# Decoder layer on eight cores: the gate's exponential on GpSimd as a power of e, and another order of two waits at the first Gelu of a group

**Profiler page.** How to read it: one execution, slowest core, us unless ns; L and a number is a source line. 1 busy time by engine, 2 the same in 40 slices (tenths; PEclk the granted TensorE clock), 3 DMA queues, 4 the chain that set the end, 5 groups by cost and what they waited for, 6 DMA issues and landing times.

```text
span 370.9 us, 8508 instructions; the slowest of 8 cores (360.5 to 370.9 us)
## 1 busy us (share of the span) xinstructions
PE 331.2 (89%) x2864; PEld 297.6 (80%) x2864; DVE 238.8 (64%) x981; ACT 214.1 (58%) x703; POOL 119.9 (32%) x129
## 2 busy tenths in 40 slices
PE   0278699999899999999899999998998998999994
PEld 0277589897897879889788999997887887888894
DVE  1566577675756597576677754857466768876734
ACT  2345366683667277566736985566459645964400
POOL 2233122431234233442412533532333553262112
PEclk9869969999999999999999999999998999999679
DMA  7967764656320124242011042150000000000000
GB/s 180 279 205 168 222 201 141 180 179 153 108 69 1 58 79 134 83 135 58 3 59 57 31 139 63 40 161 0 2 2 1 2 3 1 30 2 1 30 0 28
DMA packets 20055, 30.45 MB, mean 82 GB/s; under 512 B 2230, under 2 KB 9910, under 8 KB 20014
## 3 DMA queue, kind: packets, MB, share of 16 engines
q1 hardware_dynamic: 20014, 29.93, 27.6%
HBM read 19.96 MB, written 9.96 MB: 81 GB/s over the span
## 4 chain that ended last, share of the span: by engine, by line
PE 63%; issue 9%; DVE 7%; DMA 7%; ACT 5%; POOL 5%; SPq 3%; DVEq 0%; POOLq 0%
PE ps_f L544 10%; PE ps_f L545 9%; PE ps_f L546 9%; PE ps_t L747 7%; PE ps_s L732 7%; PE ps_mo L589 4%; DMA vx<-in_wk 4%; PE ps_mo L575 3%; POOL prob L1282 3%; PE ps_av L770 3%; ACT prob L871 3%; PE ps_av L776 3%; PE ps_f L630 2%; DMA bias<-bias_scratch 2%; PE ps_s L575 2%
## 5 line engine op out<-in xcount | busy, mean ns | idle before, releaser
L871 ACT ACTIVATE prob<-prob,low 128x128 f32<-128x128 f32 x256 | 99.7, 391 | 66.5 <-DVE low L1182 66.1
L1282 POOL TENSOR_TENSOR prob<-prob,inv 128x512 f32<-128x512 f32 x64 | 67.9, 1061 | 166.3 <-DVE inv L1191 166.2
L1202 DVE COPY prob_t<-ps_t 128x512 f32<-128x512 f32 x64 | 43.9, 686 | 27.1 <-PE ps_t L747 26.8
L871 ACT ACTIVATION_READ_ACCUMULATOR prob<-prob,low 128x1 f32 x256 | 47.9, 187 | 0.0
L747 PE MATMUL ps_t<-const,prob 128*128 128x128 f32 x256 | 41.5, 285 | 5.1 <-POOL prob L1282 4.5
L1182 DVE CUSTOM_DVE_ANT_0 prob<-ps_s,bias 128x128 f32<-128x128 f32 x128 | 29.5, 286 | 15.5 <-PE ps_s L732 9.9
L747 PEld LDWEIGHTS ps_t<-const,prob 128*128 128x128 f32 x256 | 28.5, 142 | 13.1 <-POOL prob L1282 9.1
L1182 DVE CUSTOM_DVE_ANT_0 prob<-ps_s,const 128x128 f32<-128x128 f32 x128 | 29.3, 285 | 5.0 <-PE ps_s L732 4.9
L589 PE MATMUL ps_mo<-wp_s,at 128*128 128x256 f32 x128 | 29.4, 382 | 0.0
L1001 DVE TENSOR_TENSOR c_s<-ps_f,const 128x512 f32<-128x512 f32 x32 | 21.4, 683 | 8.4 <-PE ps_f L630 6.5
L630 PE MATMUL ps_f<-toep,r_st 120*128 120x256 f32 x64 | 14.8, 329 | 13.1 <-DVE r_st L989 9.2
(11 more groups left out here) (182 smaller groups left out, 931.7 us busy)
## 6 DMA issues: line engine op xcount, KB each, us to landing
bias_scratch<-c_s SPq DMA_DIRECT2D x32, 256.0 KB, 2.7
bias<-bias_scratch SPq DMA_DIRECT2D x32, 256.0 KB, 3.3
raw<-in_x_t SPq DMA_DIRECT2D x4, 256.0 KB, 3.9
at<-in_wv SPq DMA_DIRECT2D x2, 512.0 KB, 10.3
raw<-in_ctx_t SPq DMA_DIRECT2D x4, 256.0 KB, 3.2
wp_s<-in_wproj SPq DMA_DIRECT2D x1, 1024.0 KB, 11.1
x<-in_wfc_t SPq DMA_DIRECT2D x4, 256.0 KB, 3.6
xn<-in_x SPq DMA_DIRECT2D x4, 256.0 KB, 3.4
```

The source lines that it names most:

```text
L871: nc.scalar.activation(p[:, h * T:(h + 1) * T], p[:, h * T:(h + 1) * T], ACT.Exp, bias=low[k % 2][:, h:h + 1], scale=-1.0, accum_out=total ...
L1202: nc.vector.tensor_copy(prob_t[k % 2][:, :], TP[:, :]).then_inc(prob_out[kind], 1)
L1282: nc.gpsimd.tensor_tensor(p, p, inv[k % 2][:, :].unsqueeze(2).to_broadcast([P, 4, T]), ALU.mult).then_inc(normed[kind], 1)
```

**Timings so far.**

- time, median of 3 runs: 372.44 us (372.2 to 376.37)
- profiled execution, its own time: 372.69 us
- its slowest core (core 2), span: 370.9 us
- spans of the 8 cores: 360.5 to 370.9 us
- mean granted TensorE clock of core 2: 0.958
- TensorE (PE) busy: 331.2 us, 89%
- VectorE (DVE) busy: 238.8 us, 64%
- ScalarE (ACT) busy: 214.1 us, 58%
- GpSimd (POOL) busy: 119.9 us, 32%
- ACT_TABLE_LOAD before a Gelu (L861): 11 of 1.283 us, 14.1 us
- before the gate's exponential (L851): 3 of 1.283 us
- before the attention's exponential (L871): 7 of 1.283 us

**Task.**

```python
x = _layernorm(x + self_attention(x, ...))          # 16 heads of 64, relative bias from b_nd
x = _layernorm(x + cross_attention(x, ctx_1024, ...))  # 16 heads of 16

router_logits = x @ w_gate.T
topk_vals, topk_idx = jax.lax.top_k(router_logits, 2)
router_weights = jax.nn.softmax(topk_vals, axis=-1)
gates = zeros((T, 8)).at[arange(T)[:, None], topk_idx].add(router_weights)
hmid = jax.nn.gelu(einsum('th,eih->tei', x, w_fc), approximate=False)
y = einsum('tei,ehi->teh', hmid, w_proj)
x = _layernorm(x + einsum('teh,te->th', y, gates))
```

**Change tried.** The gate's exponential goes from ScalarE (activation Exp) to GpSimd, as e raised to the power d, from a tile filled with e at the start; it stands at the same place of the step table. At the first Gelu of a group (FC with n == 0), the wait for the first expert product (pe["FC"]) comes after the waits for what frees the hidden tile, instead of before them. Nothing else is changed.

```diff
--- before.py
+++ after.py
@@ -24,6 +24,7 @@
 BIG = 1.0e9
 EPS = 1e-5
 HALF = 8
+EULER = 2.718281828459045
 
 
 BY_SEQUENCE = ("WO", "WON", "WOT", "LN2", "X2T", "X2L", "RT", "GX", "GA", "GATE", "GT", "FC", "GB", "HG", "MO",
@@ -274,6 +275,7 @@
         topi = sb("topi", 2 * 8, U32)
         topf = sb("topf", 2 * 8)
         gsc = sb("gsc", 8)
+        euler = sb("euler", 2)
         gate_1, gate_2 = sb("gate_1", 2 * NE), sb("gate_2", 2 * NE)
         gate = sb("gate", 2 * GR)
         g_t = sb("g_t", N2, F32R, GR)
@@ -324,6 +326,7 @@
         ld_w = [sem(f"ld_w{j}") for j in range(7)]
 
         w_hi, w_lo, w_lo_pool = sem("w_hi"), sem("w_lo"), sem("w_lo_pool")
+        euler_set = sem("euler_set")
         const_pool, const_dve = sem("const_pool"), sem("const_dve")
 
         dve_passed, pool_passed, sp_passed, te_passed = (sem(f"{e}_passed") for e in ("dve", "pool", "sp", "te"))
@@ -845,19 +848,15 @@
                     act.wait_ge(pe["QX"], g + 1)
                     need(act, scores["B"], 8 * g)
                     nc.scalar.activation(qx[:, :], F[:, :], ACT.Copy).then_inc(ev["QX"], 1)
-                elif what == "GX":
-                    a, b = seqs(it)[0], seqs(it)[-1] + 1
-                    act.wait_ge(tops_ready, g + n + 1)
-                    nc.scalar.activation(gsc[:, 2 + a:2 + b], gsc[:, a:b], ACT.Exp).then_inc(gexp_ready, 1)
                 elif what == "FC":
 
-                    act.wait_ge(pe["FC"], 4 * g + n + 1)
                     if n == 0 and g < NG - 1:
                         act.wait_ge(pe["WP"], sum(u[0] == "WP" for u in mob_users[:mob_users.index(("MO", 0, g))]))
                         need(act, h_lo, 4 * g)
                     elif n == 0:
 
                         act.wait_ge(summed["A"], 4 * NG)
+                    act.wait_ge(pe["FC"], 4 * g + n + 1)
                     nc.scalar.activation(hidden_of(it), packed(F, it), ACT.Gelu).then_inc(ev["FC"], 1)
 
             def exps(k):
@@ -1223,6 +1222,8 @@
         def _(pool):
             nc.gpsimd.memset(c_s[1][:, :], BIG).then_inc(const_pool, 1)
             nc.gpsimd.memset(gate[:, :], 0.0).then_inc(const_pool, 1)
+            nc.gpsimd.memset(euler[:, :], EULER).then_inc(euler_set, 1)
+            pool.wait_ge(euler_set, 1)
 
             def root(it, which):
 
@@ -1262,6 +1263,11 @@
                     root(it, 1)
                 elif what == "MOT":
                     root(it, 2)
+                elif what == "GX":
+
+                    a, b = seqs(it)[0], seqs(it)[-1] + 1
+                    pool.wait_ge(tops_ready, g + n + 1)
+                    nc.gpsimd.tensor_tensor(gsc[:, 2 + a:2 + b], euler[:, a:b], gsc[:, a:b], ALU.pow).then_inc(gexp_ready, 1)
                 elif what == "HG" and not low_on_dve(n, g):
                     m = n % 4
                     pool.wait_ge(h_hi, 4 * g + n + 1)
```

**After the run.** The edit cost 1.7% of the run time.

The changed kernel takes 378.3 us (median of 6 runs, 378.0 to 380.3) against 372.8 us before: 1.0173 times the time, 95% interval 1.0134 to 1.0212. That is 5.5 us slower. The ratios here, and the times of the two kernels that ran on another chip, leave out runs in which one half of the chip's cores was slowed or which were over 1.5% above the fastest run of the same kernel, so 378.3 over 372.8 is not exactly 1.0173. The spans of its cores run from 363.6 to 376.2 us, against 360.5 to 370.9 us. From the page of the slowest core (core 3): span, busy times, and the granted clock of TensorE in 40 slices.

A forecast was written before the change was run, and what follows sets the result against it. TensorE was taken to bound the kernel, busy 331.2 of 370.9 us. From 372.4 us, 0.6 us came off for earlier ScalarE and 0.1 us was added for later gates: 371.9 us, range 369.9 to 373.7 us.

The forecast's parts named there:

- Where the table load stands: First Gelu of the last group: its table loads while the expert product runs, so it comes about 1.4 us earlier at most.
- In groups 0 to 2 hardly anything goes.: Groups 0 to 2: almost no ScalarE time is saved there, so no gain was counted.
- the projection's wait still stands ahead of the load in group 1: First Gelu of group 1: the 6.86 us wait for the output projection stays ahead of the table load.
- The last group: Last group, both sequences: earlier ScalarE gives 0.6 us in all, in bank frees and Gelus that gate products wait for.
- The power on GpSimd: Gates: 0.56 us on GpSimd against 0.20 us on ScalarE, gates about 0.4 us later, 0.1 us taken back.
- The clock: Last 25 us: a half-clock fall beginning earlier or lasting longer loses 2 us, giving 374.5 us; slower by over 2%: 0.01.

The follow-up runs named there:

- the four kernels with the late Gelu: Changed kernel 378.3 us; kernel before with waits alone exchanged 378.0 us, with them exchanged in group 2 alone 376.9 us, with two short Gelus ahead (other chip) 380.1 us.
- the four with the Gelu on time: Kernel before 372.8 us; with power alone 374.4 us; with waits exchanged in group 1 alone 371.0 us; changed kernel, group 2 put back (other chip) 374.9 us.

**Why the prediction was wrong.**

The prediction was 371.9 us, within 369.9 to 373.7 us; the kernel takes 378.3 us. The main cause of the outcome is the exchanged waits at the first Gelu of group 2, which make that Gelu about 0.4 us late, and TensorE's granted clock, which then stands at half for longer on some of the eight cores (20.5 us of the last group on the slowest one, 10.2 us before). With the waits alone exchanged the kernel took 1.0197 times the time (1.0109 to 1.0284); with them exchanged in group 2 alone it took 376.9 us, 1.0141 times (1.0011 to 1.0272), for 0.4 us of later work; and where no wait was moved but that Gelu was put off by 0.17 us, it took 380.1 us, on another chip where the changed kernel with group 2's waits put back took 374.9 us and two runs of the kernel before 375.5 and 378.2 us.

Point by point:

- **Where the table load stands.** The prediction said that with the wait for the expert product written last, the Gelu's table is loaded while the product runs. This is the step that failed. Of several waits ahead of an activation the first written stays with the activation and the others go to the load ahead of it, so the change did the opposite: in groups 0 and 2 the load, which had waited for nothing, now waits for the product (1.28 us in group 0, 0.44 us in group 2). The trace of the kernel before already showed this: its load in group 2 starts at 315.90 us, while the expert product still runs to 316.21 us, and in group 1, where the projection is late, the load stood still for 6.86 us until it was done, though the product's wait was written first. One look at group 2's load, and not only at the last group's, would have turned the sign.
- **"In groups 0 to 2 hardly anything goes."** Wrong in all three: on cores with the clock at full, the time from VectorE's router reduction of group 0 to that of group 1 became 1.2 us longer (0.7 us with the waits alone exchanged, 0.5 us with the power alone), from 1 to 2 1.3 us shorter, from group 2 to the last group 0.3 us longer. The prediction had also said that the projection's wait still stands ahead of the load in group 1; it now stands behind it, which is the 1.3 us. These nearly cancel, which is why the work grew by 0.4 us only.
- **The last group.** The prediction gave 0.6 us for the table loads that go there. The two pairs went, and the first Gelu came 1.3 us earlier, as said, but of the 0.6 us nothing came: on cores with the clock at full, the time from the last group's first to its second router is 5.6 us before and 5.8 us after, and with the waits alone exchanged it is 5.6 us; from there to the end it is 26.3 us before and after on cores with 10.2 us at half clock. TensorE's wait between the two routers is 0.43 us before and 0.44 us after: it did not wait for the loads. (The prediction also called the last group the only place with a load for the gate's exponential. There was a third, in group 2; it stays, now in front of the attention's next exponential.) The Trainium skill, page "ScalarE: Activation LUTs", section "What ACT_TABLE_LOAD costs", gives about 1283 ns for the load; the loads of these traces take 1.28 us each. What one is worth is the wait that it stands in: nothing here, 1.3 us in group 1.
- **The power on GpSimd.** Priced at 0.1 us; it adds 0.5 us between the routers of groups 0 and 1 and 0.2 us in the last group, where VectorE waits for it. Alone it took 374.4 us, 1.0057 times the time (1.0019 to 1.0096). The prediction took 0.56 us from a power of one column; with the two columns of groups 0 to 2 it takes 0.70 us, and in group 0 VectorE stands right behind it: it waited 0.27 us for ScalarE and waits 0.81 us for GpSimd.
- **The clock.** A longer fall was named as the strongest way to the other side, left out of the sum and priced at 2 us; it cost about 5 us. Three numbers of this step do not hold: the half clock of the last group was 10.2 us on the slowest core and not some 8 us, 371.9 and 2 make 373.9 us and not 374.5 us, and 374.5 us lay outside the prediction's own range. Behind group 2's router the slowest core loses 6.2 us against the slowest of before, with the clock at half for 20.5 us of the last group instead of 10.2 us. What failed is the size; what would set the fall off had been left open, and the runs put it at group 2's late Gelu, some 20 us ahead of the last group's work. The Trainium skill, page "TensorE: Matmul & The Clock Gate", section "HAM oscillation — how this bites in real kernels", counts a cold time t as t × (1 − 1.2/2.4), half of it. By that a fall of 6.8 us would cost 3.4 us, an estimate; the traces show a little less: in the changed kernel the stretch behind group 2's router takes 27.6 us with such a fall and 24.6 us without one, 3.0 us more, and the measurement decides.

Why eight cores matter: the falls come on some cores only, and the metric is the slowest core. Each kernel was profiled once, on eight cores. In the four kernels with the late Gelu 7 of 32 cores had a fall of 6.8 us, all of them 9.1 to 9.7 us after group 2's router, and 8 of 32 the one of 20.5 us; in the four with the Gelu on time 0 of 32 had either. One such core in eight is enough. It is a matter of how often: 4 of 19 runs of the kernel before also took 375 to 382 us, each with a single long core, against 4 of 4 with the waits alone exchanged and 2 of 4 with them exchanged in group 2 alone; no trace shows what those four runs held.

Open: what in TensorE's work makes the clock fall was not tried apart. It was about fully busy in that stretch, in small products (attention products of 32 rows, and gates of 40 rows), and its longest wait there was 0.34 to 0.60 us on all 32 cores of the kernels with the late Gelu, of which 7 had the fall, and at most 0.20 us on the other 32. Why the same wait brings the fall on one core and not on the next is not shown. That the fall in the last group lasts longer because of the earlier one is what seven of eight cores show side by side (the eighth had an earlier fall of 3.4 us); it was not forced. Of the 2 us that the power alone costs, the 1.4 us beyond its 0.7 us of work are not placed either. That the changed kernel gets its time back with group 2's waits put back rests on a comparison with another chip, 378.3 against 374.9 us; side by side on that chip stand only it and the kernel before with the later Gelu, 380.1 us.

**What to carry to other kernels.**

Before moving a wait at an activation that changes tables, find in the compiled order which wait goes to the load and which to the activation: the one that comes last in time belongs on the activation, and it can be another in each group. Count a delay of TensorE, however small, with what the granted clock may do behind it: here 0.4 us at one bank cost some 4 us at the end (376.9 us against 372.6 us of the kernel before beside it, the interval of the ratio 1.0011 to 1.0272). Split a difference into work and clock by comparing cores whose clock stood, stretch by stretch, before looking for a cause in the work. And look at every run's slowest core: a median of a few runs hides how often one long core comes.

**What was not expected of the hardware.**

The granted clock halves with TensorE busy: from 350 to 360 us the slowest core is busy for 10.00 of 10 us at 0.50. In the 10 us ahead of the falls behind group 2's router TensorE waited at most 0.59 us at a time. And two Gelus of 32 columns, 0.20 us each, put the next activation off by 0.17 us only, since they overlap.
